# Three tiles a chunk of a two-layer graph kernel fetched row by row instead of gathered

## The chip, the cores and the metric

One core of one Trainium2 chip. The metric is the time of the kernel on the device, in microseconds; lower is better.

## What is computed

A graph of 6,250 nodes with 128 features and 206,250 edges, sorted by their destination. Layer 0 is a graph attention layer with four heads, layer 1 an edge-weighted attention with eight heads; each ends in a sum with its input and a layer norm. Cut to the core:

```python
# layer 0
xl = x @ W_lin.T;  x_j = xl[src];  x_i = xl[dst]              # rows fetched by src, per edge
alpha = leaky_relu((x_i*att_src).sum(-1) + (x_j*att_dst).sum(-1) + (ef*att_edge).sum(-1), 0.2)
e = exp(alpha - segment_max(alpha, dst)[dst]);  alpha = e / segment_sum(e, dst)[dst]
x1 = layernorm(x + elu(layernorm(segment_sum(x_j * alpha, dst) + bias + x) * gamma + beta))
# layer 1
q, k, v = x1 @ Wq.T, x1 @ Wk.T, x1 @ Wv.T
a = sum(q[dst] * edge_attr * k[src], over a head) / 4 * edge_weight   # k[src], v[src]: per edge
out = layernorm(x1 + segment_sum(a * v[src], dst))
```

## The kernel before

The edges stand in 1612 tiles of 128, one edge a partition. A group is 8 tiles, a pair 16, a chunk 96 tiles (12 groups, 6 pairs); there are 17 chunks, and the last has 76 tiles.

**Layer 0** (`layer0`, line 375) keeps a ring of two slots of 96 tiles (`x_rows`). GpSimd fetches a tile with one indirect DMA (line 595): 128 rows of 544 bytes of `x_table`, one for each partition, by the source indices of the tile. It works one chunk ahead of VectorE. After tile 4 of a chunk it reports the chunk before as complete (`chunk_ready`, line 600). From tile 8 on it waits every fourth tile for a point in VectorE's work on the chunk before (`follow`, lines 572 to 585). VectorE does, for each chunk: `maxima` (line 978, which first waits for `chunk_ready`), `messages` (line 1130: 12 groups, each with work for its own sums and, in `scores_onehot`, for the scores of the next chunk), `scores_so_far`, and `finish` for the nodes that are done. SyncE's queue issues the loads of the next chunk's scores in the order of its program: `next_indices` (line 529, waits for `chunk_ready`), then for each pair of groups one load `ea_pair`, and for each group a load `dst_pair` (line 551, waits for VectorE) and a load `ai_win` (line 554, waits for TensorE), then in `finish` one load `x_fin` (line 525).

**Layer 1** (`layer1`, line 1235) has three buffers of one pair each, `kv`. GpSimd fetches 16 tiles a pair (line 1369), 128 rows of 1024 bytes of `kv_table` a tile. VectorE works pair by pair (`chunk`, line 1591): it waits for the pair's rows (line 1605) and for the spread queries, multiplies, reduces and makes the messages. TensorE spreads the queries (line 1397) and sums the messages (line 1404). SyncE's queue issues `dst_pair` (line 1328), two windows of `q_table` (line 1333) and `ea` (line 1336) for each pair. After the first pair of a chunk VectorE runs `finish` for the nodes of the chunk before; ScalarE's part of it (line 1462) loads `x1_fin`, copies sums, scales, and stores the output (line 1481). In the rest of a chunk ScalarE does nothing in layer 1. How a gather is issued there:

```python
def pair(p):
    n = pool.snap(done)
    wait_here(pool, msg_made, n + p + MSG_CREDIT - BUFS + 1, pool_gate)
    for t in range(PAIR_TILES):
        ...
        pool.indirect_dma_start(kv[p % BUFS][:, t, :], None, k["kv_table"][0:NODES + WIN, :],
                                bass.IndirectOffsetOnAxis(index[:, tile:tile + 1], 0))\
            .then_inc(last_kv_in[t // GROUP] if p == PAIRS - 1 else kv_in[p % BUFS], 16)
```

Of the kernel before, what the change touches and what calls it, by code (L numbers as in the profile page):

```python
# [23 lines left out]
P = 128  # L24
# [30 lines left out]
RING_COLS = 2 * CHUNK_TILES * XROW  # L55
RAW_TILES = 28
# [43 lines left out]
def program(nc, xT, xpad, src_idx0, src_tile, dst_tile, dst_row, dst_runs, base_rep, last_rep, base_row,  # L100
# [30 lines left out]
    idx1 = den_cols[:, 0:GROUPS1 * GROUP].bitcast(I32)  # L131
    we_att = sb("we_att", [P, GROUP * HEADS0])
# [58 lines left out]
    first_idx_in = S("first_idx_in")  # L191
    raw_in = S("raw_in")
# [12 lines left out]
    def prepare_sync(sp):  # L205
# [7 lines left out]
        sp.dma_start(idx0[1], src_idx0[1, :, :]).then_inc(idx0_in, 16)  # L213
        sp.wait_ge(ones_set, 1)
# [51 lines left out]
    def prepare_vector(dve):  # L266
# [67 lines left out]
        ai_out=ai_out, src_idx0=src_idx0, src_tile=src_tile, dst_row=dst_row, dst_runs=dst_runs, ea_turned=ea_turned,  # L334
# [4 lines left out]
        we_att=we_att, ring=ring, idx0=idx0, idx_all=idx_all, idx0_in=idx0_in, idx1=idx1, work=work, dst_all=dst_all, dst_pair=dst_pair, psum=psum, bank=bank, wide=wide)  # L339
# [35 lines left out]
def layer0(nc, S, sb, shared):  # L375
# [92 lines left out]
    gathered = [S(f"gathered{i}") for i in range(2)]  # L468
    chunk_ready = S("chunk_ready")
# [42 lines left out]
    def on_sync(sp):  # L512
# [22 lines left out]
        def chunk(s):  # L535
# [4 lines left out]
            with sp.Fori(0, passes) as r:  # L540
                with sp.Fori(0, HALF // 2) as i:
                    for e in range(2):
                        v = sp.snap(visit)
                        first_group = s * CHUNK_GROUPS + 4 * i + 2 * e
                        sp.wait_ge(ea_used, v + 1)
                        sp.dma_start(ea_pair[e], k["ea_turned"][bass.DynSlice(first_group, 2), :, :]
                                     .rearrange("g p e -> p g e")).then_inc(ea_in[e], 16)
                        starts = window_starts(sp, regs, k["base_sb"], first_group, r)
                        for u in range(2):
                            sp.wait_ge(dst_used, 2 * v + u + 1)  # L550
                            sp.dma_start(dst_all[u], k["dst_row"][0:1, bass.DynSlice((first_group + u) * GP, GP)]
                                         .to_broadcast([P, GP])).then_inc(dst_in[u], 16)
                            sp.wait_ge(scores_added, 2 * v + u + 1)
                            sp.dma_start(ai_win[:, bass.DynSlice((4 * i + 2 * e + u) * (ROWS + HEADS0), HEADS0)],
                                         k["ai_table"][bass.DynSlice(starts[u], WIN), :, :].rearrange("n s h -> (n s) h"))\
                              .then_inc(ai_in[u], 16)
# [4 lines left out]
        chunk(0)  # L561
        with sp.Fori(1, CHUNKS) as s:
            next_indices(s)
            chunk(s)
            finish(s - 1)
        finish(CHUNKS - 1, FIN_LAST)

    def on_gpsimd(pool):
        ALL = 16 * CHUNK_TILES
        RAW = 16 * RAW_TILES  # L570

# [15 lines left out]
        def chunk(h, s, tiles, before, first=False):  # L587
# [17 lines left out]
        with pool.Fori(0, PAIRS) as i:  # L605
            chunk(1, 2 * i + 1, CHUNK_TILES, ALL * (i + 1) - RAW)
            chunk(0, 2 * i + 2, CHUNK_TILES, ALL * (i + 1))
        chunk(1, CHUNKS - 2, CHUNK_TILES, ALL * (PAIRS + 1) - RAW)
        chunk(0, CHUNKS - 1, LAST_TILES, ALL * (PAIRS + 1))
        pool.wait_ge(gathered[0], ALL * (PAIRS + 1) + 16 * LAST_TILES - RAW)  # L610
# [305 lines left out]
    def on_vector(dve):  # L916
# [4 lines left out]
        c_visit = counter(dve, "dve_c_visit0")  # L921
        regs = [dve.alloc_register(f"dve_base0{u}") for u in range(2)]
# [8 lines left out]
        for credit, n in ((rows_released, 2), (ea_used, 2), (dst_used, 2), (scores_added, 2), (runs_used, 1),  # L931
                          (summed, 2), (x_fin_used, 1), (fin_written, 1), (q_part_copied, 1)):
# [197 lines left out]
        def messages(s):  # L1130
# [3 lines left out]
            with dve.Fori(0, passes) as r:  # L1134
# [15 lines left out]

                pair(0, True)
# [4 lines left out]
                next_pass()  # L1156
            dve.drain().then_inc(rows_released, 1)
# [77 lines left out]
def layer1(nc, S, sb, shared):  # L1235
# [45 lines left out]

    edge_w_in = S("edge_w_in")
# [30 lines left out]
    MSG_CREDIT = BUFS  # L1313

    def on_sync(sp):
# [5 lines left out]
        def chunk(c, pairs):  # L1321
            sp.reg_load(regs[:2 * pairs], k["base_sb"][0:1, bass.DynSlice(CHUNK_GROUPS * c, 2 * pairs)])
            for i in range(pairs):
# [14 lines left out]
                sp.reg_add(due, due, 1)  # L1338

        wait_here(sp, msg_made, MSG_CREDIT, sp_gate)  # L1340
        sp.dma_start(idx, k["src_tile"]).then_inc(idx_in, 16)
        sp.wait_ge(k["first_over"], 1)
        with sp.Fori(0, passes) as r:
# [3 lines left out]
            with sp.Fori(0, CHUNKS - 1) as c:  # L1347
                chunk(c, CHUNK_PAIRS)
            chunk(CHUNKS - 1, TAIL_PAIRS)

    def on_gpsimd(pool):
# [12 lines left out]
                if tile >= TILES:  # L1364
                    continue
# [87 lines left out]
    def on_scalar(act):  # L1453
# [4 lines left out]
        fin_reg = act.alloc_register("act_fin1")  # L1458
        for credit, n in ((x1_used, 1), (fin_turned, 1), (rows_made, 1), (written, 16)):
# [31 lines left out]
    def on_vector(dve):  # L1491
# [4 lines left out]
        kv_uses = [counter(dve, f"dve_kv_uses{what}") for what in ("_long", "_short")]  # L1496
# [253 lines left out]
```

## Time and profile before

| what | value |
|---|---|
| median of 3 runs | 4139.1 us (4137.35 to 4139.41) |
| the profiled execution, its own time | 4137.91 us |
| its span in the trace | 4136.1 us |
| GpSimd busy | 3053.8 us (74%), 3231 instructions |
| VectorE busy | 2549.0 us (62%) |
| TensorE busy, matmuls | 1914.5 us (46%) |
| ScalarE busy | 254.9 us (6%) |
| DMA | 710.61 MB, 172 GB/s over the span |

Busy times are sums over instructions and say nothing of who waits for whom; the chain that ended last and the waits say that. The span is the trace's own, 1.8 us shorter than the time of the same execution. Letters behind an engine (SPq, ACTq, POOLq) are the engine's instruction queue: a DMA issue there is the time that the queue needs to start a transfer, not the transfer.

### The profile page before, as it was taken

The numbers are of one execution on the slowest core, as the hardware profiler recorded it, in microseconds if no ns is written. First come the engines' busy times: TensorE is split into PE (matmuls) and PEld (weight loads), VectorE is DVE, ScalarE is ACT, GpSimd is POOL, SyncE is SP. The second block draws the span as 40 slices with busy tenths as digits, with TensorE's granted clock in tenths as the row PEclk, the third lists the DMA queues.
The fourth block names the chain that finished last, engine by engine and source line by source line (L and its number), as shares of the span: only waits on it lengthen the run. The fifth ranks groups of instructions, "written<-read, shape, count | busy, mean of one in ns | idle before, by whom it ended". The sixth has DMA issues, their size and how long they took to land.

```text
span 4136.1 us, 43409 instructions
## 1 busy us (share of the span) xinstructions
PE 1914.5 (46%) x10559; PEld 1610.7 (39%) x10559; DVE 2549.0 (62%) x4266; ACT 254.9 (6%) x644; POOL 3053.8 (74%) x3231
## 2 busy tenths in 40 slices
PE   4644445554444554444534444444444444444444
PEld 2433233333332343333424444444444444444444
DVE  3555555655555565555656666666666666666676
ACT  1101101100111110011100000000000000000000
POOL 7777777777777777777457777777777777777776
PEclk6666667766666677666755555555555555555555
DMA  8454444454444444544356666666666666666664
GB/s 209 129 138 118 120 128 126 129 140 141 121 118 124 126 129 141 141 123 120 83 196 222 210 224 215 215 221 218 214 218 217 215 220 220 218 221 213 212 224 154
DMA packets 359060, 710.61 MB, mean 172 GB/s; under 512 B 128675, under 2 KB 215972, under 8 KB 345828
## 3 DMA queue, kind: packets, MB, share of 16 engines
q0 software_dynamic: 128960, 323.63, 28.7%
q1 hardware_dynamic: 184200, 355.51, 25.6%
q10 hardware_dynamic: 45852, 30.97, 2.4%
q8 instruction: 13, 0.21, 0.0%
q14 instruction: 35, 0.29, 0.0%
HBM read 682.05 MB, written 27.79 MB: 172 GB/s over the span
## 4 chain that ended last, share of the span: by engine, by line
POOL 43%; issue 20%; DVE 12%; DVEq 11%; PE 9%; DMA 3%; ACT 1%; POOLq 0%; SPq 0%; ACTq 0%
POOL ring L1369 28%; POOL ring L595 14%; DVEq L951 4%; DVE work L954 4%; PE psum L1404 3%; PE psum L710 2%; DMA ring<-kv_table,den_cols 2%; DVE ring L1629 1%; DVEq L1616 1%; DVEq L1611 1%; DVEq L76 1%; DVEq L1620 1%; DMA dst_pair<-dst_row_dram 1%; DVE work L1051 1%; DVE work L1054 1%
## 5 line engine op out<-in xcount | busy, mean ns | idle before, releaser
L595 POOL DMA_INDIRECT ring<-x_table,idx_all x1584 | 1499.7, 947 | 483.1 <-issue 462.4
L1369 POOL DMA_INDIRECT ring<-kv_table,den_cols x1516 | 1433.1, 945 | 461.8 <-issue 453.3
L1404 PE MATMUL psum<-work,ring 128*128 128x42 f32 x3200 | 705.3, 420 | 417.9 <-DVE ring L1629 417.9
L1404 PEld LDWEIGHTS psum<-work,ring 128*128 128x128 f32 x3200 | 690.1, 332 | 446.6 <-DVE ring L1629 446.6
L1607 DVE TENSOR_TENSOR psum<-psum,ring 128x2048 f32<-128x2048 f32 x100 | 230.0, 2300 | 578.3 <-DMA ring<-kv_table,den_cols 545.8
L710 PE MATMUL psum<-work 128*42 128x132 f32 x3232 | 484.6, 313 | 195.1 <-DVE work L1054 195.1
L1397 PE MATMUL psum<-ring,work 126*128 126x128 bf16 x1616 | 190.6, 312 | 696.9 <-DVE ring L1613 676.3
L710 PEld LDWEIGHTS psum<-work 128*42 128x42 f32 x3232 | 408.3, 135 | 250.5 <-DVE work L1054 226.9
L1397 PEld LDWEIGHTS psum<-ring,work 126*128 126x128 bf16 x1616 | 164.0, 146 | 712.3 <-DVE ring L1613 691.4
L954 DVE TENSOR_TENSOR work<-dst_pair,psum 126x1024 bf16<-126x1024 int32 x204 | 249.2, 1221 | 71.7 <-issue 40.8
L1054 DVE TENSOR_TENSOR work<-ring,psum 128x1056 f32 (+1 forms) x202 | 251.3, 1244 | 0.0
L1613 DVE TENSOR_TENSOR ring<-psum,ring 128x2048 f32<-128x2048 f32 x100 | 229.2, 2292 | 15.4 <-issue 7.8
L1521 DVE TENSOR_TENSOR work<-dst_pair,psum 126x2048 bf16<-126x2048 int32 x101 | 230.3, 2280 | 11.5 <-DMA ring<-q_table 11.5
L1617 DVE TENSOR_REDUCE psum<-ring 128x128 f32<-128x2048 f32 x100 | 229.5, 2295 | 9.1
L1629 DVE TENSOR_TENSOR ring<-ring,psum 128x2048 f32<-128x2048 f32 x100 | 228.8, 2288 | 7.4
L981 DVE TENSOR_TENSOR score<-score,ring 128x384 f32<-128x384 f32 x17 | 13.8, 812 | 263.7 <-POOLq L600 263.2
L731 PE MATMUL psum<-ident_sb,work 128*128 128x128 f32 x67 | 18.3, 427 | 323.9 <-ACT work L866 323.9
L666 PE MATMUL psum<-ident_sb,score 128*128 128x128 f32 x51 | 15.2, 433 | 291.6 <-DVE score L986 291.6
L647 PE MATMUL psum<-work,ai_win 126*48 126x512 bf16 x408 | 133.4, 411 | 22.0 <-DVE work L954 22.0
L731 PEld LDWEIGHTS psum<-ident_sb,work 128*128 128x128 f32 x67 | 11.9, 216 | 324.9 <-issue 324.9
L1066 DVE TENSOR_TENSOR sumT<-sumT,psum 128x42 f32 x202 | 40.2, 199 | 149.8 <-issue 129.1
L1051 DVE TENSOR_TENSOR work<-psum,drel 128x336 f32<-128x336 f32 x202 | 102.5, 508 | 48.1 <-issue 44.2
(214 smaller groups left out, 2062.5 us busy)
## 6 DMA issues: line engine op xcount, KB each, us to landing
dst_pair<-dst_row_dram SPq DMA_DIRECT2D x204, 512.0 KB
dst_pair<-dst_row_dram SPq DMA_DIRECT2D x101, 1024.0 KB, 5.5
ring<-ea_dram SPq DMA_DIRECT2D x101, 1024.0 KB, 5.4
ring<-x_table,idx_all POOLq DMA_INDIRECT x1584
ring<-kv_table,den_cols POOLq DMA_INDIRECT x1516, 3.0
ea_pair<-ea_turned_dram SPq DMA_DIRECT2D x102, 128.0 KB
kv_table<-work ACTq DMA_DIRECT2D x16, 512.0 KB, 3.2
ring<-q_table SPq DMA_DIRECT2D x202, 31.5 KB
```

Of the source, the lines that this page charges most:

```text
L595: pool.indirect_dma_start(x_rows[:, h * CHUNK_TILES + t, :], None, k["x_table"], bass.IndirectOffsetOnAxis(idx[h][:, t:t + 1], 0))\
L710: last = pe.matmul(rows_ps[u], onehot[u][:, t, :], message[u][:, t, :], start=t == 0, stop=t == GROUP - 1)
L954: dve.tensor_tensor(out=onehotT[u], in0=dst_all[u][0:KWIN, :], in1=node_at[u].to_broadcast([KWIN, GP]), op=ALU.is_equal).then_inc(onehotT_ ...
L1054: dve.tensor_tensor(out=message[u].rearrange("p t (f h) -> p t f h", h=HEADS0), in0=x_rows[:, bass.DynSlice((s % 2) * CHUNK_TILES + tile, ...
L1369: pool.indirect_dma_start(kv[p % BUFS][:, t, :], None, k["kv_table"][0:NODES + WIN, :], bass.IndirectOffsetOnAxis(index[:, tile:tile + 1], ...
L1397: last = pe.matmul(q_ps[:, at:at + P], onehotT[:, at:at + P], q_win[e][u], start=True, stop=True)
L1404: last = pe.matmul(sum_ps[u], message[e][:, u * GROUP + t, :], onehot[e][:, u * GROUP + t, :], start=t == 0, stop=t == GROUP - 1)
L1521: dve.tensor_tensor(out=by_group(onehotT), in0=by_group(dst_pair)[0:KWIN, :, :], in1=node_at.unsqueeze(2).to_broadcast([KWIN, 2, GP]), op= ...
L1607: dve.tensor_tensor(out=tiles3(q_ps), in0=tiles3(q_ps), in1=kv[buf][:, :, 0:FEAT], op=ALU.mult)
L1613: dve.tensor_tensor(out=prod, in0=q_ps, in1=w[e], op=ALU.mult).then_inc(q_used, 1)
L1617: dve.tensor_reduce(out=alpha, in_=prod.rearrange("p (t d) -> p t d", d=FEAT // HEADS1), axis=AX.X, op=ALU.add)
L1629: dve.tensor_tensor(out=message[e].rearrange("p t (h d) -> p t h d", h=HEADS1), in0=kv[buf][:, :, FEAT:].rearrange("p t (h d) -> p t h d", ...
```

## The change

In layer 0, tile 75 of each chunk but the first is no longer gathered by GpSimd. SyncE fetches its 128 rows with 128 DMAs of one row, each at an address from a register: three behind each group's loads (36), the other 92 after the chunk's loads and `finish`. VectorE waits for both semaphores at the head of `maxima`. In layer 1, tile 95 of each chunk but the last is fetched by ScalarE, 128 DMAs of one row into `ahead`, and copied from there into its `kv` buffer; tile 47 of each chunk but the first is fetched by SyncE, 11 rows before and 11 after each `ea` load, into `back`, and copied by ScalarE. VectorE waits for the copies before the third and the sixth pair of a chunk. Three index rows are loaded for this. The diff, cut to its core:

```diff
+FETCHED = LAST_TILES - 1
+FETCH_A_GROUP = 3
+SIDE_TILE = CHUNK_TILES - 1
+SIDE_PARTS = 4
+SYNC_TILE = SIDE_TILE // 2
 # layer 0, SyncE
+        def load_indices(s, first_row, rows):
+            sp.reg_load(row_regs[:rows], k["fetched_idx"][0:1, bass.DynSlice(s * P - P + first_row, rows)])
+        def fetch(s, t, u):
+            row = sp.snap(row_regs[u], min_val=0, max_val=NODES - 1)
+            sp.dma_start(x_rows[t:t + 1, bass.DynSlice(s % 2 * CHUNK_TILES + FETCHED, 1), :].rearrange("p o w -> p (o w)"),
+                         k["x_table"][bass.DynSlice(row, 1), :]).then_inc(fetched[0 if t < FIRST_ROWS else 1], 16)
...
-                with sp.Fori(0, HALF // 2) as i:
+                for i in range(HALF // 2):
+                    if fetching:
+                        load_indices(s, 4 * i * FETCH_A_GROUP, 4 * FETCH_A_GROUP)
...
                         for u in range(2):
+                            group_loads(s, v, group + u, starts[u], u)
+                            if fetching and i == e == u == 0:
+                                wait_here(sp, dve_to_pe, STEPS * s - STEPS + 1, sp_gate)
+                            if fetching:
+                                for n in range(FETCH_A_GROUP):
+                                    fetch(s, (group + u) * FETCH_A_GROUP + n, (2 * e + u) * FETCH_A_GROUP + n)
...
+        def fetch_rest(s):
+            for first in range(FIRST_ROWS, P, len(row_regs)):
+                rows = min(len(row_regs), P - first)
+                load_indices(s, first, rows)
+                for u in range(rows):
+                    fetch(s, first + u, u)
...
         with sp.Fori(1, CHUNKS) as s:
             next_indices(s)
-            chunk(s)
+            chunk(s, True)
             finish(s - 1)
+            fetch_rest(s)
 # layer 0, GpSimd
             for t in range(RAW_TILES if first else 0, tiles):
+                if t == FETCHED and not first:
+                    continue
 # layer 0, VectorE
         def maxima(s):
+            for i in range(2):
+                wait_here(dve, fetched[i], dve.snap(fetch_due[i]), dve_gate)
             dve.wait_ge(chunk_ready, s + 1)
 # layer 1, SyncE
+        def fetch_rows(c, first_row):
+            rows = min(ROWS_A_TURN, P - first_row)
+            sp.reg_load(row_regs[:rows], k["sync_idx"][0:1, bass.DynSlice(c * P + first_row, rows)])
+            for u in range(rows):
+                t = first_row + u
+                row = sp.snap(row_regs[u], min_val=0, max_val=NODES - 1)
+                sp.dma_start(sync_side[t:t + 1, :], k["kv_table"][bass.DynSlice(row, 1), :])\
+                  .then_inc(sync_in[t // SIDE_ROWS], 16)
+        def rows_due(c, i, half, older, newer):
+            if i < 2 and older:
+                fetch_rows(c - 1, (2 * (CHUNK_PAIRS - 2 + i) + half) * ROWS_A_TURN)
+            if i >= 2 and newer:
+                if i == 2 and half == 0:
+                    wait_here(sp, sync_copied, sp.snap(sync_done) + 1, sp_gate)
+                fetch_rows(c, (2 * (i - 2) + half) * ROWS_A_TURN)
...
+                rows_due(c, i, 0, older, newer)
                 sp.wait_ge(q_used, turn)
                 sp.dma_start(by_group(w[e]), k["ea"][bass.DynSlice(first_group, 2), :, :].rearrange("g p n -> p g n"))\
                   .then_inc(w_in[e], 16)
                 sp.reg_add(due, due, 1)
+                rows_due(c, i, 1, older, newer)
...
+        sp.dma_start(k["sync_idx"], k["sync_src"]).then_inc(sync_idx_in, 16)
+        sp.wait_ge(sync_idx_in, 16)
 # layer 1, GpSimd
-                if tile >= TILES:
+                if tile >= TILES or (tile % CHUNK_TILES == SIDE_TILE and tile < SIDE_CHUNKS * CHUNK_TILES):
+                    continue
+                if tile % CHUNK_TILES == SYNC_TILE and tile >= CHUNK_TILES:
                     continue
 # layer 1, ScalarE
+        def fetch_side(c):
+            wait_here(act, side_copied, act.snap(side_done) + 1, act_gate)
+            for t in range(P):
+                if t % SIDE_ROWS == 0:
+                    act.reg_load(row_regs, k["side_idx"][0:1, bass.DynSlice(c * P + t, SIDE_ROWS)])
+                row = act.snap(row_regs[t % SIDE_ROWS], min_val=0, max_val=NODES - 1)
+                act.dma_start(side[t:t + 1, :], k["kv_table"][bass.DynSlice(row, 1), :]).then_inc(side_in[t // SIDE_ROWS], 16)
+        def copy_side(c):
+            wait_here(act, msg_made, act.snap(done) + (c * CHUNK_PAIRS + CHUNK_PAIRS), act_gate)
+            for i in range(SIDE_PARTS):
+                wait_here(act, side_in[i], act.snap(side_done) * (16 * SIDE_ROWS) + 16 * SIDE_ROWS, act_gate)
+            act.activation(kv[(CHUNK_PAIRS - 1) % BUFS][:, PAIR_TILES - 1, :], side, ACT.Copy).then_inc(side_copied, 1)
...
+            with act.Fori(0, CHUNKS - 2) as s:
+                copy_sync_side(s + 1)
                 finish(s, s * CHUNK_PAIRS + CHUNK_PAIRS)
+                fetch_side(s + 1)
+                copy_side(s + 1)
 # layer 1, VectorE
+                    dve.wait_ge(kv_in[buf], side_rows + 16 * (PAIR_TILES * (i // BUFS + 1) - by_side - (not first_chunk)))
+                    if by_sync:
+                        wait_here(dve, sync_copied, dve.snap(sync_due) + 2, dve_gate)
+                    if by_side:
+                        wait_here(dve, side_copied, dve.snap(side_due) + 2, dve_gate)
```

## Rows read from the trace of the kernel before

**Rows 1.** The chain that ended last, by engine and by line (page, part 4).

```profile
POOL 43%; issue 20%; DVE 12%; DVEq 11%; PE 9%; DMA 3%; ACT 1%; POOLq 0%; SPq 0%; ACTq 0%
POOL ring L1369 28%; POOL ring L595 14%; DVEq L951 4%; DVE work L954 4%; PE psum L1404 3%; PE psum L710 2%; DMA ring<-kv_table,den_cols 2%; DVE ring L1629 1%; DVEq L1616 1%; DVEq L1611 1%; DVEq L76 1%; DVEq L1620 1%; DMA dst_pair<-dst_row_dram 1%; DVE work L1051 1%; DVE work L1054 1%
```

**Rows 2.** The costliest groups: busy, mean ns of one, idle before and its releaser.

```profile
L595 POOL DMA_INDIRECT ring<-x_table,idx_all x1584 | 1499.7, 947 | 483.1 <-issue 462.4
L1369 POOL DMA_INDIRECT ring<-kv_table,den_cols x1516 | 1433.1, 945 | 461.8 <-issue 453.3
```

**Rows 3.** Timeline of GpSimd in layer 0: start us, us, instruction, idle before.

```profile
1080.29 0.94 POOL L595 DMA_INDIRECT ring<-x_table,idx_all  x1 [0.30 <-issue]
1081.54 0.94 POOL L595 DMA_INDIRECT ring<-x_table,idx_all  x1 [0.30 <-issue]
```

**Rows 4.** Timeline of VectorE, layer 0: the instruction that opens a chunk.

```profile
1088.07 0.81 DVE L981 TENSOR_TENSOR score<-score,ring 128x384 f32<-128x384 f32 x1 [17.33 <-POOLq L600]
...
1208.25 0.81 DVE L981 TENSOR_TENSOR score<-score,ring 128x384 f32<-128x384 f32 x1 [17.30 <-POOLq L600]
...
1928.48 0.81 DVE L981 TENSOR_TENSOR score<-score,ring 128x384 f32<-128x384 f32 x1 [17.36 <-POOLq L600]
...
2030.97 0.81 DVE L981 TENSOR_TENSOR score<-score,ring 128x384 f32<-128x384 f32 x1
```

**Rows 5.** Waits, layer 1: us in total, times, longest us.

```profile
DVE psum L1607 <- DMA ring<-kv_table,den_cols: 545.8, 94, 7.8
```

**Rows 6.** Timeline of SyncE's queue in layer 0, two chunks.

```profile
1118.03 0.39 SPq L554 DMA_DIRECT2D ai_win<-ai_table  x1
1120.35 0.34 SPq L551 DMA_DIRECT2D dst_pair<-dst_row_dram  x1
...
1150.10 0.38 SPq L525 DMA_DIRECT2D x_fin<-xpad_dram  x1
1208.31 0.35 SPq L532 DMA_DIRECT2D idx_all<-src_idx_dram  x1
...
1211.21 0.33 SPq L551 DMA_DIRECT2D dst_pair<-dst_row_dram  x1
1211.76 0.39 SPq L554 DMA_DIRECT2D ai_win<-ai_table  x1
```

**Rows 7.** ScalarE's issues of line 254 at the start: ns min/median/max.

```profile
L254 ACTq DMA_DIRECT2D base_sb<-base_row_dram x1: 545/545/545, 1.6 to 1.6; - x1
L254 ACTq DMA_DIRECT2D fin_sb<-fin_row_dram x1: 227/227/227, 2.2 to 2.2; - x1
```

**Rows 8.** SyncE's issues of one window of q_table: ns min/median/max.

```profile
L1333 SPq DMA_DIRECT2D ring<-q_table x202: 343/350/1207, 2103.5 to 4075.9; - x101
```

**Rows 9.** Register loads: 12 registers by SyncE, 1 by ScalarE: ns min/median/max.

```profile
L1322 SPq TENSOR_LOAD <-base_sb x17: 762/919/1132, 2101.9 to 3988.2; - x17
...
L87 ACTq TENSOR_LOAD <-fin_sb x34: 274/294/851, 201.9 to 4062.6; - x34
```

**Rows 10.** DMA issues: KB each, median us to landing.

```profile
ring<-att_dram SPq DMA_DIRECT2D x1, 4.0 KB, 2.1
```

**Rows 11.** Timeline of SyncE's queue, the last chunk of layer 0.

```profile
1990.83 0.38 SPq L525 DMA_DIRECT2D x_fin<-xpad_dram  x1
```

**Rows 12.** Timeline of layer 1 around a chunk's first pair, all engines.

```profile
2604.12 2.30 DVE L1607 TENSOR_TENSOR psum<-psum,ring 128x2048 f32<-128x2048 f32 x1 [7.75 <-DMA ring<-kv_table,den_cols]
...
2609.28 0.63 ACT L1472 ACTIVATE ring<-sumT 128x512 f32 x1 [106.55 <-DVE sumT L1531]
...
2618.14 0.89 SPq L1333 DMA_DIRECT2D ring<-q_table  x2
...
2624.39 0.40 ACTq L1481 DMA_DIRECT2D out_dram<-ring  x1
```

**Rows 13.** Timeline of SyncE's queue in the pair behind it.

```profile
2628.53 0.41 SPq L1336 DMA_DIRECT2D ring<-ea_dram  x1
2636.95 0.36 SPq L1328 DMA_DIRECT2D dst_pair<-dst_row_dram  x1
```

**Rows 14.** DMA queues: packets, MB, share of 16 engines over the span.

```profile
q0 software_dynamic: 128960, 323.63, 28.7%
...
q10 hardware_dynamic: 45852, 30.97, 2.4%
```

**Rows 15.** A stretch of layer 1: us, busy by engine, PEclk, DMA share, GB/s.

```profile
2300.00:3900.00 1600.00, 726.49 (x3894) 691.43 (x3895) 1075.13 (x1099) 27.76 (x65) 1210.07 (x1281) 0.50 0.67 217
```

More of the change, by code:

```diff
@@ L131, in program @@
     idx1 = den_cols[:, 0:GROUPS1 * GROUP].bitcast(I32)
+    side_idx, sync_idx = (den_cols[0:1, GROUPS1 * GROUP + i * SIDE_CHUNKS * P:GROUPS1 * GROUP + (i + 1) * SIDE_CHUNKS * P].bitcast(I32)
+                          for i in range(2))
+    fetched_idx = den_cols[32:33, 0:(CHUNKS - 1) * P].bitcast(I32)
     we_att = sb("we_att", [P, GROUP * HEADS0])
@@ L191, in program @@
     first_idx_in = S("first_idx_in")
+    fetched_idx_in = S("fetched_idx_in")
     raw_in = S("raw_in")
@@ L468, in layer0 @@
     gathered = [S(f"gathered{i}") for i in range(2)]
+    fetched = [S(f"fetched{i}") for i in range(2)]
+    FIRST_ROWS = CHUNK_GROUPS * FETCH_A_GROUP
     chunk_ready = S("chunk_ready")
@@ L533, in next_indices, with group_loads, chunk @@
                          k["src_idx0"][bass.DynSlice(s + 1, 1), :, :].rearrange("o p n -> (o p) n")).then_inc(idx_in, 16)
-        def chunk(s):
+        row_regs = [sp.alloc_register(f"sp_row0{u}") for u in range(4 * FETCH_A_GROUP)]
+        def load_indices(s, first_row, rows):
[4 more added lines that the diff above has]
+                         k["x_table"][bass.DynSlice(row, 1), :]).then_inc(fetched[0 if t < FIRST_ROWS else 1], 16)
+        def group_loads(s, v, group, start, u):
+            sp.wait_ge(dst_used, 2 * v + u + 1)
+            sp.dma_start(dst_all[u], k["dst_row"][0:1, bass.DynSlice((s * CHUNK_GROUPS + group) * GP, GP)]
+                         .to_broadcast([P, GP])).then_inc(dst_in[u], 16)
+            sp.wait_ge(scores_added, 2 * v + u + 1)
+            sp.dma_start(ai_win[:, group * (ROWS + HEADS0):group * (ROWS + HEADS0) + HEADS0],
+                         k["ai_table"][bass.DynSlice(start, WIN), :, :].rearrange("n s h -> (n s) h")).then_inc(ai_in[u], 16)
+        def chunk(s, fetching):
             sp.wait_ge(runs_used, s + 1)
@@ L921, in on_vector @@
         c_visit = counter(dve, "dve_c_visit0")
+        fetch_due = [counter(dve, f"dve_fetch_due0{i}") for i in range(2)]
+        CREDIT = 16
+        for due in fetch_due:
+            dve.reg_add(due, due, CREDIT)
         regs = [dve.alloc_register(f"dve_base0{u}") for u in range(2)]
@@ L1279, in layer1 @@
     by_group = lambda t: t.rearrange("p (u c) -> p u c", u=2)
+    side = k["ahead"][:, 0:2 * FEAT]
+    SIDE_ROWS = P // SIDE_PARTS
+    side_idx_in = S("side_idx_in")
+    side_in = [S(f"side_in{i}") for i in range(SIDE_PARTS)]
+    side_copied = S("side_copied")
+    sync_side = k["back"][:, 0:2 * FEAT]
+    sync_idx_in = S("sync_idx_in")
+    sync_in = [S(f"sync_in{i}") for i in range(SIDE_PARTS)]
+    sync_copied = S("sync_copied")
     edge_w_in = S("edge_w_in")
@@ L1319, in on_sync, with chunk @@
         regs = [sp.alloc_register(f"sp_base1{u}") for u in range(CHUNK_GROUPS)]
-        def chunk(c, pairs):
+        sync_done = counter(sp, "sp_side1")
+        row_regs = [sp.alloc_register(f"sp_row1{u}") for u in range(ROWS_A_TURN)]
+        def fetch_rows(c, first_row):
[13 more added lines that the diff above has]
+                fetch_rows(c, (2 * (i - 2) + half) * ROWS_A_TURN)
+        def chunk(c, pairs, older=False, newer=False):
             sp.reg_load(regs[:2 * pairs], k["base_sb"][0:1, bass.DynSlice(CHUNK_GROUPS * c, 2 * pairs)])
@@ L1458, in on_scalar @@
         fin_reg = act.alloc_register("act_fin1")
+        side_done = counter(act, "act_side1")
+        sync_done = counter(act, "act_sync_side1")
+        row_regs = [act.alloc_register(f"act_row1{u}") for u in range(SIDE_ROWS)]
+        act.dma_start(k["side_idx"], k["side_src"]).then_inc(side_idx_in, 16)
         for credit, n in ((x1_used, 1), (fin_turned, 1), (rows_made, 1), (written, 16)):
```

84 lines of the change are left out of this document (59 added, 25 removed).

## The prediction

> **What bounds the kernel now.** I read the chain first [rows 1]: the two gather lines of GpSimd hold 42% of it and "issue" another 20%. The costliest groups say what that issue is: each gather is busy 0.95 us and follows 0.30 us of idle time that nothing else ends [rows 2], and the timeline shows the beat, one gather each 1.25 us [rows 3]. So GpSimd issues without a pause: 96 tiles make 120 us. The opening instruction of VectorE's chunks confirms it for layer 0: 120.2 us from one to the next (over seven chunks 120.1 each), each after a wait of 17.3 us for GpSimd [rows 4]. In layer 1 VectorE waits 5.8 us a pair (545.8 / 94) for gathered rows [rows 5]. One place differs: the last chunk of layer 0 has only 76 tiles, and there VectorE opens without a wait, 102.5 us after the chunk before [rows 4]: its own work is the bound. The change takes from the right engine; the question is whether SyncE's and ScalarE's queues can deliver in time.
>
> **What it removes.** 48 gathers: 16 in layer 0, 32 in layer 1. At 1.25 us each [rows 3] the 32 of layer 1 give 40.0 us, as all of it is paced by GpSimd. In layer 0 15 of the 16 shorten a chunk that VectorE waits for: 18.7 us; the one in the last chunk gives nothing. After that a chunk of layer 0 lasts 118.9 us and VectorE's wait in it is still 16 us; in layer 1 two of six pairs last 18.75 us, and 4.5 us of VectorE's wait are left. Neither becomes the bound. Upper end of the gain: 58.7 us.
>
> **What a row costs.** It adds 6144 DMAs of one row. No row of the trace has one in a loop with an address from a register, so I bound it. The issue of a transfer with one partition on one side stands twice, at the start: 0.23 us and 0.55 us [rows 7]. A window of q_table, 126 partitions, takes 0.35 us and comes again after 0.54 us [rows 8, 12], so 0.19 us lie around it for register work. In layer 0, where both addresses move, the gap ahead of the ai_win issue is 0.22 us [rows 6]. A row in layer 0 thus costs 0.45 us by the shorter single issue, 0.57 by the window, 0.77 by the longer single issue; in layer 1 0.42, 0.54 and 0.74. I take 0.45 and 0.42: a single row is the same kind of transfer as the shorter one, and the longer stands directly behind two issues of 128 partitions, for which it may be waiting. I keep the others for the range.
>
> The Trainium skill speaks against this change. "DMA: Bandwidth & Descriptors", section "Rules for kernel authors", wants many small transfers made into one, as below 64 KB one pays mostly overhead. By it a row of 0.5 KB is charged like a window of 31.5 KB, which is the second rival's price.
>
> **Layer 0, SyncE.** In the groups, the tightest gap is 1.93 us, between the end of an ai_win issue and the next dst_pair [rows 6]; three rows take 1.35 us, so they are hidden there (cover gone at 0.64 us a row; then loads of the groups come late, with some us of VectorE's waits next). The register loads at the head of each four groups, 0.92 us for 12 registers [rows 9], lie ahead of an ea_pair load that is a group early. The other 92 rows are the matter. x_fin's issue ends 62.4 us after the chunk opens (1088.07 to 1150.48), and SyncE then idles to 1208.31, 57.8 us [rows 4, 6]. The rows' start: 62.4 + 1.35 for the last group's three + 0.25 for closing the loop = 64.0. Eight register loads: 8 x 0.92 = 7.4. Landing of the last row: 2.1, as the smallest load [rows 10]. So VectorE can open the next chunk 73.5 + 92p us after this one, p being the price of a row. With p = 0.45 (0.447 unrounded) that is 114.6, against 118.9 for GpSimd: hidden, with 4.3 us to spare. The border is p = 0.494. In the last chunk VectorE would open at 102.5, and SyncE's x_fin issue ends 62.7 us after the opening [rows 4, 11]: rows in at 73.8 + 41.1 = 114.9, so VectorE waits 12.4 us once, on the path. Layer 0: -18.7 + 12.4 = -6.3 us. The two new waits of VectorE cost some 0.1 us a chunk ahead of a wait that is longer anyway: nothing.
>
> **Layer 1, ScalarE.** Its chunk runs: store issued 20.7 us after the chunk's first pair opens (2604.12 to 2624.79) [rows 12], 0.5 of loop work (estimate), four loads of 32 registers (by the slope between 1 and 12 registers, 0.29 and 0.92 [rows 9], 2.06 each: 8.2), 128 rows, landing 2.1, a copy of at most 0.63 (its copy of twice the columns [rows 12]): 32.1 + 128 x 0.42 = 85.9. The sixth pair's gathered rows are there at 100 - 2.5 = 97.5, and lateness up to VectorE's 5.8 us is taken up by the next pair. Hidden; nothing is lost up to p = 0.56. The second copy waits for the message of a chunk's last pair; queued behind it is the x1_fin load, which VectorE wants a whole pair's work later: nothing.
>
> **Layer 1, SyncE.** 11 rows and a load are 0.92 + 4.6 = 5.5 us, twice a pair. They lie in the gaps from the windows to ea, 2619.03 to 2628.53, and from ea to dst_pair, 2628.94 to 2636.95 [rows 12, 13]: 9.5 and 8.0 us, shortened by 1.25 in some pairs. Each load they stand before is issued over a pair ahead of its use. Nothing; nor does the wait for the index row at the start, some 3 us ahead of loads that a first gathered pair of 20 us covers.
>
> **Sum.** -40.0 - 18.7 + 12.4 = -46.3 us. The profiled execution (4137.9, span 4136.1, so 1.8 around it) would come to 4091.6; it lies 1.2 under the median, so 4139.1 - 46.3 = 4092.8, say **4093 us**. Below p = 0.45 the wait in the last chunk shrinks, at most to the full 58.7: 4080.
>
> **Rivals.** (1) *SyncE's 92 rows outlast the gather in layer 0.* VectorE, and GpSimd through its waits in `follow`, then go at 73.5 + 92p: 15 chunks lose 73.5 + 92p - 120.1 each, the last 92p - 28.7, layer 1 gives 40. For: p is bounded only from 0.45 to 0.77 and the border is at 0.494; against: the shorter single issue. At the window's 0.57 a chunk takes 125.9: +87 + 24 - 40 = +71, 4210 us, slower; at 0.77, 4504. It decides from p = 0.52; under it the kernel still gains, and p = 0.536 gives 4160. (2) *ScalarE's 128 rows come late in layer 1.* At 0.54 they end at 101.2, 3.7 late and absorbed. At 0.58, the mean of the two single issues with 0.19 around it, they are 8.9 late, 3.1 beyond what is absorbed; 16 chunks give back 50: 4143. Shared issue with SyncE could bring this. (3) *The rows pile up on one DMA engine.* In the stretch of layer 1 the engines are busy 67% [rows 15]. If all 256 rows of a chunk went to one engine, each with a packet for its semaphore, at the mean 35 ns a packet of ScalarE's queue (2.4% of 16 x 4136 us over 45852) they add 18 us to 79 of 117.5; at 147 ns, the mean of the gathers' queue, 38 for a row's data, and 117 of 117.5 would be full [rows 14]. Then gathered rows land late and at worst layer 1's gain is gone: 4133. [...] (4) That the change would not thin the gathers: the skipped tiles are constants of the program, so no chance.
>
> **Chances.** The forecast 0.57. Rival 1 has 0.34, as its border lies 0.05 us above my price: 0.07 still faster, 0.05 within 0.2%, 0.22 slower. Rival 2 0.04 (slower), rival 3 0.05 (0.03 faster, 0.02 same). 0.2% is 8.3 us, about what a measurement of this kernel can tell from no change. Faster 0.67, same 0.07, slower 0.26. The range: from 4080 (all of the gain) to 4160 (p = 0.536); what is left out is rival 1 beyond that, some 0.15, and rival 2's worse part.
>
> **What would show it.** In the changed profile: 1568 gathers in layer 0 and 1580 (of 1612) in layer 1, still 1.25 us apart; VectorE's opening instruction 118.9 us apart in layer 0, released by GpSimd (by a DMA, and further apart, if rival 1 holds), and at about 115 us for the last; SyncE's row issues 0.45 us apart. In layer 1 five in six pairs' openings released by gathered rows, none by ScalarE's copies; if those release the sixth pair, rival 2 holds. A longer landing of the gathers means rival 3. Row issues at 0.50 us or more make the prediction wrong.

## The result and the profile after

The changed kernel takes 4980.2 us (median of 8 runs, 4974.11 to 4986.39); the kernel before, on the same chip, 4138.9 us. The ratio is 1.2035 [1.2021, 1.2048]: a fifth slower. The forecast was 4093 us, in a range that ended at 4160.

I read the chain that ended last first (page, part 4). It answers to [rows 1], where GpSimd led with 43%.

```profile
SPq 40%; POOL 24%; issue 17%; PE 7%; DVE 5%; DMA 4%; DVEq 3%; ACT 1%; POOLq 0%; ACTq 0%
SPq L555 28%; POOL ring L1463 24%; SPq L551 4%; SPq L554 3%; PE psum L1498 2%; PE psum L753 2%; DMA ring<-kv_table,den_cols 1%; SPq L563 1%; SPq L560 1%; DMA dst_pair<-dst_row_dram 1%; SPq L82 1%; DVE ring L1771 1%; DVEq L1758 1%; SPq L579 1%; DMA ring<-x_table 1%
```

SyncE's queue is now 40% of the chain, and one line of it, L555 (the row transfers of layer 0), 28%. The gathers of layer 1 are still there; those of layer 0 are gone from it. Next, the groups of the costliest instructions (page, part 5; columns as in [rows 2]):

```profile
L638 POOL DMA_INDIRECT ring<-x_table,idx_all x1568 | 1482.3, 945 | 1305.6 <-DVE ahead L1040 816.9
L1463 POOL DMA_INDIRECT ring<-kv_table,den_cols x1485 | 1403.9, 945 | 452.8 <-issue 447.6
...
L1030 DVE TENSOR_TENSOR score<-score,ring 128x384 f32<-128x384 f32 x17 | 13.9, 816 | 1025.7 <-DMA ring<-x_table 1024.8
```

1568 gathers in layer 0, as forecast. But VectorE's opening instruction (L1030) waits 1024.8 us in 16 chunks for a DMA, and GpSimd in turn waits 816.9 us for VectorE, at the points of `follow`. The timeline of VectorE at three of the openings, which answer to [rows 4]:

```profile
997.47 0.82 DVE L1030 TENSOR_TENSOR score<-score,ring 128x384 f32<-128x384 f32 x1 [64.97 <-DMA ring<-x_table]
...
1171.90 0.82 DVE L1030 TENSOR_TENSOR score<-score,ring 128x384 f32<-128x384 f32 x1 [64.94 <-DMA ring<-x_table]
...
2911.92 0.81 DVE L1030 TENSOR_TENSOR score<-score,ring 128x384 f32<-128x384 f32 x1 [64.51 <-DMA ring<-x_table]
```

And all 17 of them in one row, with the first and the last start (view of line 1030):

```profile
L1030 DVE TENSOR_TENSOR score<-score,ring x17: 810/814/861, 127.6 to 2911.9; 128x384 f32<-128x384 f32 x17
```

(2911.9 - 127.6) / 16 = 174.0 us a chunk, where it was 120.1, and each is released by a transfer from x_table, not by GpSimd. The timeline of SyncE's queue in the chunk that opened at 997.47 shows what those transfers do; it answers to [rows 6]:

```profile
1064.61 2.60 SPq L555 DMA_DIRECT2D ring<-x_table  x3
1067.49 0.36 SPq L560 DMA_DIRECT2D dst_pair<-dst_row_dram  x1
...
1068.63 2.59 SPq L555 DMA_DIRECT2D ring<-x_table  x3
1072.44 0.40 SPq L538 DMA_DIRECT2D x_fin<-xpad_dram  x1
1074.29 95.94 SPq L555 DMA_DIRECT2D ring<-x_table  x92
1173.37 0.36 SPq L545 DMA_DIRECT2D idx_all<-src_idx_dram  x1
```

The queue has no pause in the groups any more: three rows take 2.60 us, and the next dst_pair issue follows at once. x_fin's issue ends 75.4 us after the opening (1072.84 - 997.47), where it was 62.4. Then 92 rows take 95.9 us. Last, the issue of one row by line (ns min/median/max), first of layer 0, then by ScalarE and by SyncE in layer 1:

```profile
L555 SPq DMA_DIRECT2D ring<-x_table x2048: 662/683/1052, 130.7 to 2910.0; - x187
...
L1588 ACTq DMA_DIRECT2D ahead<-kv_table x2048: 234/234/937, 2989.9 to 4853.5; - x187
...
L1394 SPq DMA_DIRECT2D back<-kv_table x2048: 224/228/351, 3009.5 to 4876.3; - x187
```

A row of 1024 bytes in layer 1 is issued in 0.23 us, one of 544 bytes in layer 0 in 0.68. From start to start a row of layer 0 is (2.59 - 0.683) / 2 = 0.954 us in the groups of three. This is p of the prediction, which took 0.45. It is read from one group; over all rows the median step without a register load between is 0.926.

**Layer by layer.** The first gather from kv_table parts the two layers. In the trace of before and in that of after (view of its line):

```profile
L1369 POOL DMA_INDIRECT ring<-kv_table,idx_all x96: 942/946/1031, 2099.6 to 2218.5; - x96
```

```profile
L1463 POOL DMA_INDIRECT ring<-kv_table,idx_all x95: 942/946/1031, 2980.8 to 3098.4; - x95
...
DMA to landing us min/median/max: 2.7/2.7/3.4
```

Layer 0 ends 881.2 us later (2980.8 - 2099.6). Layer 1 lasts 4977.6 - 2980.8 = 1996.8 us, before 4136.1 - 2099.6 = 2036.5: 39.7 us less, against 40.0 forecast. Of layer 0, 15 chunks lose 174.0 - 120.1 each, 808 us, and the last 173.6 - 102.5 = 71.

### The profile page after: what moved, and what is told of

It is laid out like the page before. It is cut to its first block, busy times and chain, and to the rows that moved or that the text cites. A ratio compares the mean times of both kernels' runs of the same rounds, so it can differ in the third digit from the quotient of the medians.

```text
span 4977.6 us, 63079 instructions
## 1 busy us (share of the span) xinstructions
PE 2011.9 (40%) x10559; PEld 1674.7 (34%) x10559; DVE 2555.4 (51%) x4266; ACT 267.9 (5%) x676; POOL 3006.2 (60%) x3183
## 4 chain that ended last, share of the span: by engine, by line
SPq 40%; POOL 24%; issue 17%; PE 7%; DVE 5%; DMA 4%; DVEq 3%; ACT 1%; POOLq 0%; ACTq 0%
SPq L555 28%; POOL ring L1463 24%; SPq L551 4%; SPq L554 3%; PE psum L1498 2%; PE psum L753 2%; DMA ring<-kv_table,den_cols 1%; SPq L563 1%; SPq L560 1%; DMA dst_pair<-dst_row_dram 1%; SPq L82 1%; DVE ring L1771 1%; DVEq L1758 1%; SPq L579 1%; DMA ring<-x_table 1%
## 5 line engine op out<-in xcount | busy, mean ns | idle before, releaser
L638 POOL DMA_INDIRECT ring<-x_table,idx_all x1568 | 1482.3, 945 | 1305.6 <-DVE ahead L1040 816.9
L1463 POOL DMA_INDIRECT ring<-kv_table,den_cols x1485 | 1403.9, 945 | 452.8 <-issue 447.6
L753 PE MATMUL psum<-work 128*42 128x132 f32 x3232 | 554.5, 343 | 211.5 <-DVE work L1103 209.0
L753 PEld LDWEIGHTS psum<-work 128*42 128x42 f32 x3232 | 460.9, 151 | 281.8 <-DVE work L1103 239.7
L1030 DVE TENSOR_TENSOR score<-score,ring 128x384 f32<-128x384 f32 x17 | 13.9, 816 | 1025.7 <-DMA ring<-x_table 1024.8
L1749 DVE TENSOR_TENSOR psum<-psum,ring 128x2048 f32<-128x2048 f32 x100 | 230.0, 2300 | 536.4 <-DMA ring<-kv_table,den_cols 505.4
```

The source lines that it names most:

```text
L638: pool.indirect_dma_start(x_rows[:, h * CHUNK_TILES + t, :], None, k["x_table"], bass.IndirectOffsetOnAxis(idx[h][:, t:t + 1], 0))\
L753: last = pe.matmul(rows_ps[u], onehot[u][:, t, :], message[u][:, t, :], start=t == 0, stop=t == GROUP - 1)
L1749: dve.tensor_tensor(out=tiles3(q_ps), in0=tiles3(q_ps), in1=kv[buf][:, :, 0:FEAT], op=ALU.mult)
```

## The experiments

Ratios are to the kernel before, run on the same chip; its median was 4147.1 us beside the first four kernels (each layer alone, the constant destination, the five lengths) and 4139.2 beside the last four. The kernels with a ratio ran four times; the others ran once, and no difference read from them is near the 12 us that the changed kernel's own times spread over.

**1. Each layer alone.** The change of layer 1 without that of layer 0, and the reverse:

```diff
 # layer 1 alone: layer 0 as before
...
-            chunk(s, True)
+            chunk(s, False)
             finish(s - 1)
-            fetch_rest(s)
...
 # layer 0 alone: the function layer1 is that of the kernel before
```

> The change of layer 1 alone (layer 0 gathers all its tiles again). Theory A, that the loss is all layer 0's and layer 1 gives what 32 gathers cost: 4139 - 40 = 4099 us, within 3. Rival B, that the rows of layer 1 cost as well and the two traces hide it (a later start, slower ends): 4110 us or more. No effect on layer 0's opening instructions: 120.1 us apart.

> The change of layer 0 alone. Theory A: 4980 + 40 = 5020 us, and the opening instructions of VectorE's chunks 174 us apart as in the changed kernel. Rival B: less than 5010.

Layer 1 alone: 4107.95 us, ratio 0.9907 [0.989, 0.9924], -39.1 us. Layer 0 alone: 5025.79 us, ratio 1.2119 [1.2099, 1.214], +878.7 us. Together 839.6, and the whole change costs 841.3. The 4099 us of the expectation counted from 4139; the kernel before took 8 us more beside this run, and so the difference is what bears on it. VectorE's openings in layer 0 are 120.0 us apart in the first of the two kernels ((1928.8 - 128.4) / 15) and 174.0 in the second ((2913.3 - 129.8) / 16). The two halves do not touch each other; all the loss is in layer 0, and layer 1 is worth its forecast.

```diff
-            sp.dma_start(x_rows[t:t + 1, bass.DynSlice(s % 2 * CHUNK_TILES + FETCHED, 1), :].rearrange("p o w -> p (o w)"),
+            sp.dma_start(x_rows[t:t + 1, h * CHUNK_TILES + FETCHED, :],
...
-        with sp.Fori(1, CHUNKS) as s:
+        with sp.Fori(0, (CHUNKS - 1) // 2) as turn:
+            for h in (1, 0):
+                s = 2 * turn + 2 - h
```

> The whole change, but SyncE's loop over the chunks of layer 0 takes two chunks a turn, so that the destination of each row is a constant; the source row still comes from a register. Theory A, that a row is dear because a destination in a register has the transfer cut into eight pieces: the issue falls from 0.69 to 0.23 us, a row costs 0.43 us, the rows of a chunk are in before GpSimd's gathers are, the chunks open 118.9 us apart, the last one at about 117, and the time is 4095 us (4085 to 4105). Rival C, that rows are dear in layer 0 for another reason (544 bytes, the small table, the queue's other loads): the issue stays near 0.7 us and the time above 4900.

4101.61 us, ratio 0.989 [0.9873, 0.9906], -45.5 us (the prediction's sum was -46.3). Its profiled execution took 4091.19 us, where the prediction had 4091.6; the other three took 4101 to 4102, beside a kernel before that was 8 us slower than the one the prediction counted from. SyncE's queue (view of line 555, then the timeline) and VectorE's last two openings:

```profile
L555 SPq DMA_DIRECT2D ring<-x_table x2048: 237/241/952, 130.9 to 2020.8; - x187
...
1968.69 1.12 SPq L555 DMA_DIRECT2D ring<-x_table  x3
1970.98 0.41 SPq L538 DMA_DIRECT2D x_fin<-xpad_dram  x1
1972.65 48.37 SPq L555 DMA_DIRECT2D ring<-x_table  x92
```

```profile
1907.52 0.81 DVE L1032 TENSOR_TENSOR score<-score,ring 128x384 f32<-128x384 f32 x1 [15.68 <-POOLq L645]
...
2022.11 0.81 DVE L1032 TENSOR_TENSOR score<-score,ring 128x384 f32<-128x384 f32 x1 [11.52 <-DMA ring<-x_table]
```

The same 2048 rows are issued in 0.24 us and follow each other after (1.12 - 0.241) / 2 = 0.44 us (median of all steps without a register load between: 0.432). The chunks are released by GpSimd again, and the last one by SyncE's rows, 114.6 us after the one before (forecast 114.9), after a wait of 11.5 us (forecast 12.4). The step that failed is found: the price of a row in this form.

The packets agree (page, part 3, SyncE's queue of the changed kernel and of this one):

```profile
q1 hardware_dynamic: 221068, 358.81, 22.1%
```

```profile
q1 hardware_dynamic: 192396, 358.76, 26.3%
```

The bytes are nearly the same (4 bytes for each packet that only tells of the landing), the packets 28672 more with the cut rows, which is 14 for each of the 2048 rows. By the sizes recorded in the traces a whole row has one packet of 544 bytes and one of 4, and a cut row eight of 68 and eight of 4.

**3. Is it the register, the cut, or the number of pieces?** The changed kernel with rows of five lengths by turns. By the recorded operands they go in 1, 2, 4, 8 and 16 pieces, all with the destination in a register. This kernel leaves out the rest of most rows, so its result is not the right one, and its total is not compared:

```diff
+            if t % 5 == 0:
+                sp.dma_start(to(17), of(17)).then_inc(done, 16)
+            elif t % 5 == 1:
+                sp.dma_start(to(34), of(34)).then_inc(done, 16)
...
+            else:
+                sp.dma_start(to(128), of(128)).then_inc(done, 16)
```

> The changed kernel, but of each fetched row of layer 0 only the first 17, 34, 68, 136 or 128 numbers are fetched, in turn from row to row; the rest of the row keeps what stood there, so the output is not the reference's. The destination is in a register throughout; the transfers have 1, 2, 4, 8 and 16 pieces. Theory A: the one of 1 piece is issued in 0.23 us, 8 pieces in 0.69, and if each piece costs the same, (0.69 - 0.23) / 7 = 0.066 us, then 2 in 0.30, 4 in 0.43, 16 in 1.22. Rival D, that a cut transfer loses a fast path once and pieces cost little: 2, 4, 8 and 16 pieces all in 0.55 to 0.75. Rival C, that the destination's register is what costs: 1 piece in 0.5 us or more.

It took 4727.4 us. Lines 559 to 567 are 1, 2, 4, 8 and 16 pieces:

```profile
L559 SPq DMA_DIRECT2D ring<-x_table x416: 234/247/764, 131.0 to 2651.2; - x139
...
L561 SPq DMA_DIRECT2D ring<-x_table x416: 645/666/946, 131.5 to 2651.7; - x139
...
L563 SPq DMA_DIRECT2D ring<-x_table x416: 659/675/1020, 132.5 to 2652.6; - x139
...
L565 SPq DMA_DIRECT2D ring<-x_table x400: 672/697/997, 134.6 to 2649.5; - x134
...
L567 SPq DMA_DIRECT2D ring<-x_table x400: 568/582/1197, 135.6 to 2650.4; - x134
```

My theory, a price for each piece, fell: two pieces cost 0.42 us more than one, and eight hardly more than two. One piece is issued in 0.25 us although its destination is in a register. The lengths differ as well (68 to 544 bytes), but length is not the reason: whole rows of 544 and of 1024 bytes are issued in 0.24 and 0.23. So the issue is slow because the row is cut at all.

The reverse is a constant destination with a cut row. The builder joins a whole row again, so each of the eight pieces is 16 of its 17 numbers, and this kernel leaves every 17th number of a fetched row at 0:

```diff
-            sp.dma_start(x_rows[t:t + 1, h * CHUNK_TILES + FETCHED, :],
-                         k["x_table"][bass.DynSlice(row, 1), :])
+            sp.dma_start(x_rows[t:t + 1, h * CHUNK_TILES + FETCHED, :].rearrange("p (a b) -> p a b", a=8)[:, :, 0:16],
+                         k["x_table"][bass.DynSlice(row, 1), :].rearrange("p (a b) -> p a b", a=8)[:, :, 0:16])
```

> The destination is constant as in e3, but each row is moved as eight pieces of 16 numbers, 17 apart (every 17th number of a fetched row stays 0). Theory A: it is the cut that makes the issue slow, whoever makes it. Row issues 0.58 to 0.70 us as in the changed kernel, x_fin's issue 75 us after the opening, openings 174 us apart and released by a DMA, about 4975 us. Rival: it is the destination in a register that makes it slow. Then the issues stay at 0.24 us, the openings at 118.9, and the time at 4091 to 4102.

4831.77 us, 148 us under the changed kernel. The view of its line 555, the timeline of the queue, and the openings:

```profile
L555 SPq DMA_DIRECT2D ring<-x_table x2048: 654/660/1069, 130.5 to 2761.3; - x187
...
1349.73 2.43 SPq L555 DMA_DIRECT2D ring<-x_table  x3
1353.36 0.41 SPq L538 DMA_DIRECT2D x_fin<-xpad_dram  x1
1355.04 89.20 SPq L555 DMA_DIRECT2D ring<-x_table  x92
...
L1032 DVE TENSOR_TENSOR score<-score,ring x17: 810/811/816, 128.5 to 2763.3; 128x384 f32<-128x384 f32 x17
```

The issue is 0.66 us, so the cut alone makes it slow; the rival, that the register does, is out. But the openings are 164.7 us apart, not 174: a row goes from 0.44 to (2.43 - 0.66) / 2 = 0.885 us by the cut, and the last 0.07 to 0.954 come with the register destination (by the medians of all steps 0.432, 0.857 and 0.926). Part of that stands in the issue (0.660 against 0.683), part in the register work of line 554, whose row for the changed kernel is the first here and for this run the second (ns min/median/max):

```profile
L554 SPq FUSED_REGOPS  x2048: 82/82/132, 130.4 to 2909.8; - x187
```

```profile
L554 SPq FUSED_REGOPS  x2048: 44/50/60, 130.4 to 2761.2; - x187
```

**4. Is it the form, or the time of the queue?** A constant destination, and each row in two transfers of half its numbers, so that all 4096 issues are of the fast kind:

```diff
+            for part in (slice(0, XROW // 2), slice(XROW // 2, XROW)):
+                sp.dma_start(x_rows[t:t + 1, h * CHUNK_TILES + FETCHED, part],
+                             k["x_table"][bass.DynSlice(row, 1), part]).then_inc(fetched[0 if t < FIRST_ROWS else 1], 16)
```

> The constant destination, each row fetched by two transfers of half its numbers, each in one piece. Theory A: SyncE's queue is what counts, so a chunk opens 73.5 + 92 p after the one before, plus what the groups overrun. The issues stay 0.24 us; a second one a row makes p 0.69 if it adds only its issue and 0.89 if its register work too. Openings 137 us apart by the first (some 4370 us), up to 167 by the second (some 4860). Rival: only issues of the slow kind hold SyncE up, and fast ones fit twice: openings 119 apart, about 4100.

4817.73 us. The same three views of this run (its first row is line 556, its last the openings):

```profile
L556 SPq DMA_DIRECT2D ring<-x_table x4096: 237/238/1096, 130.9 to 2748.4; - x196
...
1344.09 2.40 SPq L556 DMA_DIRECT2D ring<-x_table  x6
1347.65 0.41 SPq L538 DMA_DIRECT2D x_fin<-xpad_dram  x1
1349.32 88.14 SPq L556 DMA_DIRECT2D ring<-x_table  x184
...
L1033 DVE TENSOR_TENSOR score<-score,ring x17: 811/812/815, 129.2 to 2749.8; 128x384 f32<-128x384 f32 x17
```

Issues of 0.24 us, and yet the openings are 163.8 us apart. A transfer costs the queue (2.40 - 0.238) / 5 = 0.43 us, of which its issue bar is little over half, and six of them in a group take what three cut rows take. So it is the queue's time that bounds layer 0; a slow row and two fast ones are worth nearly the same.

**5. The groups.** In the changed kernel three rows a group no longer fit into the gap. One row should:

```diff
-FETCH_A_GROUP = 3
+FETCH_A_GROUP = 1
...
-        row_regs = [sp.alloc_register(f"sp_row0{u}") for u in range(4 * FETCH_A_GROUP)]
+        row_regs = [sp.alloc_register(f"sp_row0{u}") for u in range(12)]
```

> The changed kernel with one row behind each group's loads instead of three, and 116 behind finish instead of 92. Theory A: three slow rows are longer than the 1.93 us gap and push x_fin from 62.4 to 75.4 us after the opening; one row fits, so x_fin's issue comes at 63 to 66. The rows behind it take 116 x 1.043 = 121 us, and the openings are 188 to 191 apart: some 5210 us. Rival: x_fin is late for another reason (the longer program, GpSimd held back by VectorE), it stays at 75, and the openings are about 200 apart: some 5400.

5203.38 us. One opening of VectorE, and SyncE's queue behind it:

```profile
1256.34 0.81 DVE L1030 TENSOR_TENSOR score<-score,ring 128x384 f32<-128x384 f32 x1 [85.66 <-DMA ring<-x_table]
```

```profile
1320.62 0.40 SPq L538 DMA_DIRECT2D x_fin<-xpad_dram  x1
1322.46 120.03 SPq L555 DMA_DIRECT2D ring<-x_table  x116
```

x_fin's issue comes 64.3 us after the opening instead of 75.0, and the openings are 187.7 us apart (129.3 to 3133.2 over 16). That is 10.7 us earlier; without any rows in the groups it was 62.0 (1150.10 - 1088.07) [rows 4, 6]. The rows in the groups were what pushed it back.

**6. A version without the wait that the prediction foresaw.** The last chunk of layer 0 has VectorE as its bound, so its tile 75 goes back to GpSimd, on top of the constant destination:

```diff
-                if t == FETCHED and not first:
+                if t == FETCHED and not first and tiles == CHUNK_TILES:
...
-        maxima(CHUNKS - 1)
+        maxima(CHUNKS - 1, False)
```

(`False`: it doesn't wait for rows. SyncE's last two chunks are written out behind the loop, the last without rows.)

> The constant destination, and in the last chunk of layer 0 tile 75 is gathered by GpSimd again. Theory A: the last chunk there is bounded by VectorE, so one gather more costs nothing and the wait of 11.5 us for SyncE's rows goes. VectorE opens it 102 to 103 us after the chunk before, the other chunks stay 118.9 apart, and the profiled execution comes to 4091.2 - 12 = 4079; against the kernel before -57 us, 0.986. Rival: the next wait stands right behind (the last chunk's loads or its gathers), and no more than 5 us come: 4086 or more.

4078.59 us, ratio 0.9854 [0.9838, 0.9871], -60.6 us; profiled 4078.74, which is 12.4 below the profiled run of the second experiment. By the medians, each against the kernel before beside it, it is 15.1 (60.6 - 45.5). The last opening has no wait any more, 102.9 us after the one before:

```profile
1907.79 0.82 DVE L1039 TENSOR_TENSOR score<-score,ring 128x384 f32<-128x384 f32 x1 [15.80 <-POOLq L652]
...
2010.70 0.80 DVE L1039 TENSOR_TENSOR score<-score,ring 128x384 f32<-128x384 f32 x1
```

This version is faster than the changed kernel, and by 1.5% faster than the kernel before.

## Why the prediction was wrong, by its own steps

**What bounds the kernel, and what is removed: right.** 48 gathers are gone (1568 left in layer 0; 1485 + 95 = 1580 in layer 1). Each gather was worth 1.25 us wherever GpSimd was still the bound: 39.7 us of 40.0 in layer 1, and chunks of 118.9 us in layer 0 (second experiment: openings from 1075.6 to 1907.5 over seven chunks).

**The price of a row in layer 0: the step that failed.** The prediction took 0.45 us and kept 0.77 as the upper end; it is 0.954. It set a row of layer 0 equal to the shorter of two constant transfers at the start [rows 7], as "the same kind of transfer", and added the register gap of an ai_win load. By their recorded operands both transfers at the start go in one piece, so neither could show what a row in eight pieces costs. With the row in one piece the price is 0.44, as taken; the upper end failed for the same reason, since no one-partition transfer of before had been issued in pieces. The first rival named the right mechanism (rows outlast the gather) and was given 0.34, but was priced only up to 4504 us. Its border, 0.494, fits the runs (at 0.44 the rows are hidden, at 0.86 they are not); none lies nearer to it.

**The groups.** "Cover gone at 0.64 us a row" fits the runs (0.44 is covered, 0.885 is not) and was not carried into the rival's time. At 0.954 three rows are 2.86 us in a gap of 1.93: x_fin's issue ends at 75.4 us instead of the 63.75 forecast (62.4 + 1.35). At 0.44 it ends at 63.9. With p = 0.954, the first rival's sum gives 4139.1 + 15 x (161.3 - 120.1) + 59.1 - 40 = 4776 us; 16 chunks x 11.6 us of the groups add 186: 4961, against 4980 measured.

**The sum for a chunk** comes within 0.2 to 1.7 us in every run. From the measured end of x_fin's issue the prediction's terms are 0.25 (loop) + 7.4 (register loads) + 92p + 2.1 (landing):

| run | p, us | x_fin ends | sum | openings apart |
|---|---|---|---|---|
| constant destination (last chunk) | 0.44 | 63.9 | 114.1 | 114.6 |
| two transfers a row | 2 x 0.432 | 72.8 | 162.1 | 163.8 |
| constant, cut | 0.885 | 73.3 | 164.5 | 164.7 |
| as changed | 0.954 | 75.4 | 172.9 | 174.0 |
| as changed, one row a group (116p, ten loads) | 0.954 | 64.7 | 186.9 | 187.7 |

That it comes so near is luck in part. The p of the table are those of one group of three; by the medians of all steps the cut rows cost 0.03 less. Against that, in the three runs with cut rows a load of 12 registers among the rows takes 1.15 us (0.91 to 0.92 in the two with whole rows), where the prediction had 0.92, and the two errors nearly cancel.

**The last chunk.** The wait was forecast at 12.4 us and measured at 11.5 where p is 0.44; with the rows taken away there the opening came 11.7 us sooner (102.9 instead of 114.6). In the changed kernel it lasts 64.5 us, as in all others.

**Layer 1.** On ScalarE and VectorE, one chunk (timelines of the changed kernel):

```profile
3497.30 0.44 ACTq L1579 DMA_DIRECT2D out_dram<-ring  x1
3500.70 59.93 ACTq L1588 DMA_DIRECT2D ahead<-kv_table  x128
3565.40 0.42 ACT L1594 ACTIVATE ring<-ahead 128x256 f32<-128x256 f32 x1 [68.22 <-DMA ahead<-kv_table]
```

```profile
3476.88 2.30 DVE L1749 TENSOR_TENSOR psum<-psum,ring 128x2048 f32<-128x2048 f32 x1 [6.21 <-DMA ring<-kv_table,den_cols]
...
3574.68 2.30 DVE L1749 TENSOR_TENSOR psum<-psum,ring 128x2048 f32<-128x2048 f32 x1 [7.97 <-DMA ring<-kv_table,den_cols]
...
DVE psum L1749 <- DMA ring<-kv_table,den_cols: 505.4, 94, 8.5
```

From the end of the store's issue to the end of the last row's it is 62.9 us (3560.63 - 3497.74), forecast 62.5 (0.5 + 8.2 + 53.8). The copy ends 88.9 us after the chunk's first pair opened (3565.82 - 3476.88), forecast 85.9: the last row lands 4.8 us after its issue, not 2.1. The sixth pair opens at 97.8 and is released by gathered rows, like all others, so the second rival did not come. VectorE's wait is 5.4 us a pair (505.4 / 94), as forecast: (4 x 5.8 + 2 x 4.5) / 6 = 5.4.

**One DMA engine.** The third rival did not come: the gathers of layer 1 land after 2.7 us, at most 3.4 (3.1 and 6.6 in the kernel before), where it expected them late. The Trainium skill ("DMA: Bandwidth & Descriptors", section "Why a DMA increments its semaphore by 16 and not by 1") says that software can split a contiguous row so that more engines take part. No run here shows which engine served what; but the eight pieces of layer 0 are such a split, and in this kernel it bought nothing and cost 0.44 us a row: the last cut row is in 1.7 us after its issue (1170.23 to 1171.90), the last whole row of the second experiment 1.1 us (2021.02 to 2022.11).

The rule of the same page that the prediction weighed, in section "Rules for kernel authors", has transfers below 64 KB mostly overhead. It made a row as dear as a window, 0.57, which is too low for the cut row (0.954) and too high for the whole one (0.44). Against the change as such it did not hold here: with whole rows the 6144 small transfers paid, as they ran on queues that had the time.

## What to carry to other kernels

Before pricing a DMA that a change adds, look at how it will stand in the program: how many pieces it is cut into, and whether an address in a register changes that. Two lines that read alike in the source can differ twofold in the queue's time (0.44 and 0.954 us here), and unrolling a loop by two, so that the ring's slot is a constant, was all it took here. Price a queue by the distance from start to start, not by the bar, and carry a cover that is gone into the rival's time as well; the bound of a price should hold the case that no row of the trace has shown.

## What the runs showed of the hardware that was not expected

- The issue of a one-partition transfer on SyncE's queue has two levels: 0.23 to 0.25 us in one piece, 0.58 to 0.70 us when it is cut, almost whatever the number of pieces (2: 0.666, 4: 0.675, 8: 0.697, 16: 0.582). Loads of 128 partitions on the same queue stand between, at 0.34 to 0.36 us (dst_pair), so neither the number of pieces nor that of bytes sets it alone. What the queue does in the further 0.4 us no run here tells. The Trainium skill ("Perfetto Trace Analysis", section "DMA Instruction — HWDGE (DVE, Sync)") has the bar end after those semaphore increments that are left to the issuing queue. If each piece has an engine and an increment of its own, as its packet of 4 bytes suggests, 16 pieces leave none and would by this rule be the shortest of the cut ones, as they are. But one piece leaves most and is the shortest of all, so that is not the 0.4 us.
- Between two transfers of 0.24 us the queue passes another 0.2 us, in part on register work (0.05 us a row in line 554): two halves of a row take 0.86 us.
- The jump back of the now much longer loop is dear. In the run with the constant destination and the cut, two chunks make a turn. Inside a turn SyncE's queue passes from the last row's issue to the next load in 0.2 us (1609.93 to 1610.13), at a turn's end in 3.2 (1774.23 to 1777.40). The changed kernel has the same, 3.1 us, in each chunk (1170.23 to 1173.37); 2.5 to 2.8 of it lie between the branch and the next instruction. The trace shows what falls there: in all 15 jumps back one packet of 8192 bytes on the queue of the instructions, which starts 0.9 to 1.2 us after the branch, and SyncE goes on 1.0 to 1.2 us after the packet's end. That queue (q14 on the page) has 309 packets in the changed kernel and 35 in the kernel before, where the jump of the same loop takes 0.12 us (1150.83 to 1150.95). So the jump waits for code to be loaded, as far as the coincidence shows it; no run changed the length of the code alone. It costs little here: the 3 us lie behind the row that VectorE waits for, and the next chunk's first load starts 1.5 us after VectorE's opening (1173.37 against 1171.90), where it was 0.06 (1208.31 against 1208.25).
- The last 1 KB row of a chunk in layer 1 landed 4.8 us after its issue in the chunk shown and 3.8 to 6.4 in 14 of the 16 chunks, with the DMA engines busy 69% (3200 to 4800 us). In layer 0, with the engines busy 33% (900 to 1800 us), the last row took 1.7; the smallest load of before took 2.1 [rows 10].
